# Eight more edge-attribute loads are issued from inside the first block pass of a graph network kernel

**Profiler page.** One profiled execution on the slowest core, in us unless ns is written; L12 is line 12 of the kernel. 1 busy time (PEld: TensorE's weight loads), 2 busy tenths in 40 slices (PEclk: granted clock), 3 DMA queues, 4 the chain that ended last, 5 costly groups with the idle time before them and its releaser, 6 DMA issues.

```text
span 4283.6 us, 102465 instructions
## 1 busy us (share of the span) xinstructions
PE 3469.3 (81%) x27150; PEld 2892.1 (68%) x27151; DVE 2892.4 (68%) x7616; ACT 1719.6 (40%) x4018; POOL 2086.3 (49%) x2054
## 2 busy tenths in 40 slices
PE   7589999999568679996477787787788778778776
PEld 6356666666368578884277777757777775777775
DVE  8869999999657466664166656656656665665666
ACT  0035555555235220002133356643336663333665
POOL 0037777777777746667500067710007770001775
PEclk9969999999789789996799999999999999999999
DMA  9101111111168878882077767737766763776775
GB/s 315 33 18 47 45 45 45 46 47 45 45 214 271 116 217 271 272 259 65 10 214 214 215 189 203 203 94 215 215 206 194 204 200 100 215 213 196 203 203 171
DMA packets 728665, 674.08 MB, mean 157 GB/s; under 512 B 158714, under 2 KB 617073, under 8 KB 728599
## 3 DMA queue, kind: packets, MB, share of 16 engines
q1 hardware_dynamic: 615511, 350.55, 28.6%
q0 software_dynamic: 113088, 322.80, 25.5%
HBM read 330.51 MB, written 342.63 MB: 157 GB/s over the span
## 4 chain that ended last, share of the span: by engine, by line
PE 32%; POOL 21%; DVE 19%; issue 18%; DMA 4%; DVEq 3%; ACT 1%; SPq 0%; POOLq 0%; ACTq 0%
POOL units L631 18%; PE ps L809 14%; PE ps L812 11%; PE ps L984 6%; DVE mid L1541 6%; DVE mid L1525 6%; DVE spread_a L1521 3%; DMA units<-y_sb 3%; POOL codes L640 3%; DVEq L1541 1%; DVEq L389 1%; DVEq L1466 1%; DVE y_sb L1147 1%; DMA y_sb<-units,y_sb 0%; DVE y_sb L1115 0%
## 5 line engine op out<-in xcount | busy, mean ns | idle before, releaser
L667 POOL DMA_INDIRECT mid<-msgs,block_idx x750 | 724.6, 966 | 1408.6 <-DMA msgs<-mid 1147.6
L809 PE MATMUL ps<-mid 128*128 128x128 f32 (+3 forms) x7668 | 1115.0, 288 | 195.1 <-DVE mid L1541 187.5
L678 ACT ACTIVATE mid<-ps 100x50 f32<-100x50 f32 (+3 forms) x1869 | 765.0, 421 | 1093.3 <-PE ps L812 706.8
L631 POOL DMA_INDIRECT units<-y_sb,mid x784 | 868.9, 1108 | 505.3 <-issue 505.3
L809 PEld LDWEIGHTS ps<-mid 128*128 128x128 f32 (+3 forms) x7668 | 817.7, 173 | 360.5 <-issue 313.8
L812 PE MATMUL ps<-y_sb,mid 128*128 x6552 | 790.6, 279 | 285.3 <-DVE mid L1525 285.2
L812 PEld LDWEIGHTS ps<-y_sb,mid 128*128 128x128 f32 x6552 | 752.8, 193 | 325.0 <-issue 325.0
L1541 DVE TENSOR_SCALAR mid<-iota,slot_lo,slot_w 128x128 f32<-128x128 f32 x2250 | 651.6, 361 | 354.2 <-PE ps L809 331.1
L812 PEld LDWEIGHTS ps<-mid 100*128 100x128 f32 (+2 forms) x1886 | 329.0, 196 | 237.3 <-ACT mid L678 107.9
L678 ACT ACTIVATE mid<-zeros,slot_w 128x128 f32<-128x128 f32 x750 | 365.1, 487 | 265.2 <-PE ps L809 265.1
L812 PE MATMUL ps<-mid 100*128 100x50 f32 (+2 forms) x1886 | 428.7, 318 | 15.8 <-DVEq L1222 5.3
(11 more groups left out here) (247 smaller groups left out, 3263.2 us busy)
## 6 DMA issues: line engine op xcount, KB each, us to landing
msgs<-mid SPq DMA_DIRECT2D x819, 256.0 KB, 2.5
units<-y_sb SPq DMA_DIRECT2D x250, 260.0 KB
units<-zeros SPq DMA_DIRECT2D x25, 1300.0 KB
y_sb<-in_edge_attr_dram SPq DMA_DIRECT2D x54, 256.0 KB
units<-y_sb,mid POOLq DMA_INDIRECT x784
mid<-msgs,block_idx POOLq DMA_INDIRECT x750, 3.6
y_sb<-in_edge_attr_dram SPq DMA_DIRECT2D x44, 224.0 KB
codes<-code,code_at POOLq DMA_INDIRECT x250
```

Source lines behind the costliest of these rows:

```text
L631: nc.gpsimd.indirect_dma_start(out=units, out_offset=bass.IndirectOffsetOnAxis(ap=row_of[:, i * CH + k:i * CH + k + 1], axis=0), in_=stage ...
L667: nc.gpsimd.indirect_dma_start(out=rows[:, s % RB, :], out_offset=None, in_=msg_blocks, in_offset=bass.IndirectOffsetOnAxis(ap=block_idx[: ...
L678: return nc.scalar.activation(o, i, func, **kw)
L809: return nc.tensor.matmul(o, a, b, start=False, stop=False, skip_group_check=True)
```

**Old kernel.**

- median time: 4282.99 us
- profiled execution: 4285.31 us, its span 4283.6 us
- busy share: PE, DVE, ACT, GpSimd: 81%, 68%, 40%, 49%
- chain that ended last, by line: GpSimd L631 (attribute scatter) 18%; PE L809 14%; PE L812 11%; PE L984 6%
- matmuls of the first block pass (ps<-y_sb, L812): 2000, 8 a block
- attribute scatters (L631): 784 calls, 868.9 us busy, 505.3 us of issue before them
- code scatters (L640): 250 calls, 244.4 us busy, 84.0 us of issue before them

**Reference program.**

```
edge_index = jnp.stack([src, dst])                    # 100000 edges, 3125 nodes, dst sorted
# layer 0
h = x @ W_lin + b_lin
msg = h[dst] + (edge_attr @ W_edge + b_edge)          # edge_attr: 100000 x 64
aggr = jax.ops.segment_sum(msg, src, num_segments=3125)
x = _layernorm(x + relu(aggr))
# layer 1: three relational convolutions, 8 edge types
u = relu(rgcn_conv(x, src, dst, edge_type, W1, root1, b1))
u = relu(rgcn_conv(u, src, dst, edge_type, W2, root2, b2))
x = _layernorm(x + rgcn_conv(u, src, dst, edge_type, W3, root3, b3))

def rgcn_conv(x, src, dst, etype, W, root, bias):
    seg = dst * r + etype
    sums = jax.ops.segment_sum(x[src], seg, num_segments=n * r)
    cnt = jax.ops.segment_sum(ones, seg, num_segments=n * r)
    h = (sums / jnp.maximum(cnt, 1.0)[:, None]).reshape(n, r, -1)
    return jnp.einsum('nrf,rfo->no', h, W) + x @ root + bias
```

**Modification.** One constant is changed. It sets `stop`, the number of chunks whose loads are issued ahead of the wait for the codes: (98 - 12) // 4 * 4 = 84 before, (98 - 22) // 4 * 4 = 76 after. Loads 76 to 83 move from the loop ahead of the codes into the first block pass, which now issues load 76 after block 7, load 77 after block 15, and so on to load 97 after block 175; before, it issued load 84 after block 7 and load 97 after block 111.

```
-    LATE = 12
+    LATE = 22
```

**Effect.** Faster: a run takes 0.69% less time than it did.

The changed kernel takes 4253.52 us (median of five runs, 4252.96 to 4259.55), the kernel before 4281.82 us beside it; the ratio is 0.9931 with a 95% interval of 0.992 to 0.9943. It is faster, by 28 us.

A forecast was written before the change was run, and what follows sets the result against it. The gather was taken to wait for the later of block pass and GpSimd's queue: 36.6 us of waiting, less 5 us and 1 or 2 us, starts it about 30 us earlier; 4253 us expected, between 4243 and 4270 us.

The forecast's parts named there:

- The mechanism: Block pass: no longer held by SyncE's loop of attribute loads, it starts when the codes are made, 59 us earlier.
- two terms of the sum: GpSimd's losses before the gather: 5 us for load 76 landing late, 1 or 2 us for a colder TensorE clock.
- 64 calls of 1.27 us before 1200 us: SyncE's load loop: its last load, 75, needs scatter 71, 64 calls earlier, about 1115 us, before the codes are made.
- The cap: Start of the gather: only 36.6 of the 59 us can count, since the pass then ends ahead of GpSimd.
- The sum: Start of the gather: 36.6 us less 5 us and 1 or 2 us, so about 30 us earlier.
- GpSimd's wait for the first late load: GpSimd at chunk 76: load issued about 1158 us, scatter due at 1160 us, 5 us taken off for landing.
- 1 or 2 us for a colder TensorE clock: TensorE: after the longer gap its clock is colder, which takes 1 or 2 us from the gain.
- The way to the other side: Block pass: late loads queue behind block stores, GpSimd starves 3 us at each of 22 chunks; 4315 us; slower 0.05.
- the end at 1480 us: Block pass: ends near 1480 us, at 1.10 us a block until the scatters end, about 1.9 us beside the codes.
- the hole that is filled: VectorE before the block pass: waits 59.0 us for the reload of the destination codes.

**Why the prediction was right.**

The kernel took 4253.52 us; 4253 us were forecast. The mechanism was right; that the two agree to 0.5 us is luck, since the five runs lie 6.6 us apart and two terms of the sum were off.

**The main cause: SyncE's stores of the block pass no longer stand behind eight attribute loads, so the pass starts 58 us earlier, and the kernel is 28 us faster.** The block pass makes 250 blocks from the destination codes, and SyncE stores each; GpSimd gathers the stored blocks for the second pass. In SyncE's program the loads ahead of the pass each wait for the scatter of the chunk four before (a chunk's scatter is eight calls of GpSimd). Before the change the last of them, load 83, waited for scatter 79 and was issued at 1199.0 us, while the codes that start the pass were made at 1135.8 us; now the last one, load 75, waits for scatter 71 and is issued by 1110.5 us, before the codes are made. SyncE in the kernel before, its waits at the loads from 1100 to 1215 us and its store of the codes, and last the same store in the kernel after:

```profile
SPq L472 <- DMA units<-y_sb,mid: 89.3, 9, 16.2
...
1200.12 0.40 SPq L508 DMA_DIRECT2D dst_codes<-y_sb  x1
...
1137.15 0.40 SPq L508 DMA_DIRECT2D dst_codes<-y_sb  x1
```

The first block store moved from 1209.4 to 1151.6 us. The forecast has a slip here that changes nothing: 64 calls of 1.27 us before 1200 us is 1119 us, not 1115, and either is earlier than the codes. The control is the kernel that stores and reloads the codes early but keeps those eight loads ahead of the first block store: it took 0.9997 (0.9986 to 1.0008) of the time before, so the early codes alone bring nothing, and the place of the loads against the stores is what brings the gain.

**The cap was read rightly too.** The gather waits for the later of the pass and GpSimd's queue. It was forecast that only the 36.6 us count that GpSimd had stood waiting for the last block store, less what GpSimd itself loses. The pass in fact ended 85.3 us earlier, and the gather started only 29.0 us earlier. What remains is GpSimd's queue, the attribute scatters and then 110 code scatters: with 30 of the code scatters moved from ahead of the gather to behind it, the gather started another 36.9 us earlier, and the time stayed (4251.58 us), since the codes come back behind it.

**The sum.** GpSimd's codes began 8.1 us later (1383.2 to 1391.3): 12.2 us of waits for loads, less 3.4 us of busy time (868.9 to 865.5) and 0.6 us of issue (505.3 to 504.7). 36.6 - 8.1 = 28.5 us, against 29.0 us by which the gather moved, 29.9 us at the last code scatter, and 28.3 us in the timed medians. The span of the profiled run is 2.5 us shorter than that accounts for; no line read here has these 2.5 us to itself.

**Two terms were mis-sized, and cancelled in part.** Neither had a row behind it. GpSimd's wait for the first late load was put at 5 us and was 11.85 us. GpSimd in the kernel after (start, length, instruction, idle time before it):

```profile
1152.02 0.97 POOL L631 DMA_INDIRECT units<-y_sb,mid  x1 [0.31 <-issue]
1164.85 0.97 POOL L631 DMA_INDIRECT units<-y_sb,mid  x1 [11.85 <-DMA y_sb<-in_edge_attr_dram]
1166.12 0.96 POOL L631 DMA_INDIRECT units<-y_sb,mid  x1 [0.30 <-issue]
```

SyncE issued the load at 1160.4 us, 2 us later than forecast, and it was in 4 us later; but the scatter was due at 1153.3 us and not at 1160, because the trace before has a single scatter call of 7.80 us that is absent here. Counted from 1160 us the load came 4.9 us late, so the 5 us were right for the load and wrong for GpSimd. In the kernel before that call lies on the chain that ended last:

```profile
1118.96 7.80 POOL units L631
```

There it puts off scatter 79, and with it the pass, by about 6.8 us. In the kernel after it would only have shortened the wait, since the load sets the 1164.85 us either way. So of the 29.0 us by which the gather moved between these two traces up to 6.8 us (an estimate, 7.80 less the usual 0.97) can belong to the call and not to the change. In which of the timed runs such a call fell is not on record, so how much of the 28.3 us it makes is open.

The other term, 1 or 2 us for a colder TensorE clock, was not seen: the granted clock was 0.50 (the lower of the two levels) while TensorE stood idle from 1476 to 1530 us, but the pass of the gathers, from its first to its last matmul, took 376.1 us against 375.7 before.

**The way to the other side is real, four chunks further.** It was named as GpSimd starving for loads that queue behind block stores. With 22 loads in the pass it did so for the first of them only, since GpSimd takes 8 x 1.27 = 10.2 us a chunk (0.97 us of a call and 0.30 us of issue) and the pass issues a load every 9 us or so. With loads 72 to 75 moved into the pass as well, the pass could not start any earlier (first store again at 1151.6 us, the codes bound it), but GpSimd stood 56.2 us, 55.0 of them before chunk 72, and the kernel took 4293.35 us, 1.0027 of the time before. With four loads fewer in the pass than the change has, it took 4254.49 us, not told apart from the change, and in its trace the gather waited for the pass again, for 7.84 us.

**Why the pass's end moved more than its start.** Beside the code scatters a block takes about twice as long: before the change (186 + 355) / 8 = 68 blocks in the 143 us from 1382 to 1525 us, or 2.1 us each; with it 43 blocks in the 91 us from 1382 to 1473 us, again 2.1 us; beside the attribute scatters 62 / (452 / 8) = 1.10 us. An earlier start leaves fewer blocks for the slow stretch, 43 instead of 98 at 1382 us. The forecast had the end at 1480 us for this reason; the last store was issued at 1472.7 us.

**What to carry to other kernels.**

Here SyncE issued its transfers in the order of its program (the store of the codes came 1.1 us after the last load, at 1200.1 us), so a load that waits for a slow consumer also holds every store written behind it. Before moving such loads back, read from the trace when the next thing in the program could have run, and when the consumer will want each moved load. Bound the gain by the next wait: the time that the second runner-up already stood waiting (36.6 us here), not the hole that is filled (59 us). Of the places tried here the edge lies on one side: with four loads more in the pass the consumer starved for 55 us and the gain was gone, with four fewer the time was not told apart.

**What the runs showed of the hardware.**

In this kernel the scatters of codes, pieces of 4 bytes, slow the block stores beside them far more than their own share of the DMA engines' time would have it. The DMA queues of the kernel after, in three stretches (packets, MB, share of 16 engines; q1 carries SyncE's stores and loads, q0 GpSimd's scatters): beside attribute scatters from 1260 to 1380 us, beside code scatters from 1395 to 1470 us, and code scatters alone from 1476 to 1530 us.

```profile
q1 hardware_dynamic: 27103, 31.50, 80.1%
q0 software_dynamic: 2995, 3.13, 8.9%
...
q1 hardware_dynamic: 4375, 8.04, 77.2%
q0 software_dynamic: 1856, 0.03, 4.2%
...
q0 software_dynamic: 1370, 0.02, 1.9%
```

By themselves the codes take 1.9% of the engines' time. Beside them the block stores hold 77.2% of it to move 8.04 MB in 75 us, 107 GB/s; beside the attribute scatters SyncE's stores and loads held 80.1% for 31.50 MB in 120 us, 263 GB/s. The packets of the stores are then long, not many, and ScalarE, which fills the buffers that are stored, stands 52.6 of the 75 us until stores have landed. The place in the pass is not the cause: before the change, when the code scatters had ended at 1524.5 us, a block took 33 / (243 / 8) = 1.09 us, and with loads 72 to 97 in the pass, where the codes began only at 1431.9 us, the 250 blocks took 282 us, 1.13 us each. The Trainium skill, page "DMA: Bandwidth & Descriptors", section "Issuing engines are not separate DMA queues", says that DMAs started by different engines run on the same 16 DMA engines and interleave; this trace is in keeping with it, since GpSimd's scatters alter the pace of SyncE's stores (1.10 to 2.1 us a block), but no view here shows where the two meet. Why pieces of 4 bytes do it and rows of 260 bytes do not, no run here shows.

One scatter call of about 7.8 us, between 1116 and 1119 us, stands in three of the seven traces (before, load 76 ahead of the pass, and loads 80 to 97 inside it), where the median call takes 0.97 to 0.99 us. Its cause is open; it is as large as some of the differences discussed here.
